# Issuing the final store from ScalarE in place of the sync engine

### What does this kernel compute?

```python
# x0: int32 (1024, 12500) of zeros and ones; W: float32 (12500, 16)
m = (x0 > 0).astype(W.dtype)
s = m @ W
q = m @ jnp.sum(W * W, axis=-1)
y = 0.5 * (jnp.sum(s * s, axis=-1) - q)      # float32 (1024,)
```

### Which lines change?

The store of `y` is issued by ScalarE's instruction stream instead of the sync engine's, and the wait for its landing behind the block moves with it. The semaphores, the values that are waited for, and the source and destination of the store stay as they are. The loads ahead of the block stay on the sync engine.

```diff
-        def end_store(sp):
-            sp.wait_ge(out_stored, 16)
+        def end_store(act):
+            act.wait_ge(out_stored, 16)
 
         with nc.Block() as block:
 
-            @block.sync
-            def _(sp):
-                sp.wait_ge(close_done, CLOSE_STEPS)
-                sp.dma_start(out, y[:, :]).then_inc(out_stored, 16)
+            @block.scalar
+            def _(act):
+                act.wait_ge(close_done, CLOSE_STEPS)
+                act.dma_start(out, y[:, :]).then_inc(out_stored, 16)
...
-        end_store(nc.sync)
+        end_store(nc.scalar)
```

### What does the profiler show before the change?

How to read it: one execution, slowest core, us unless ns; L and a number is a source line. 1 busy time by engine, 2 the same in 40 slices (tenths; PEclk the granted TensorE clock), 3 DMA queues, 4 the chain that set the end, 5 groups by cost and what they waited for, 6 DMA issues and landing times.

```text
span 126.5 us, 1938 instructions
## 1 busy us (share of the span) xinstructions
PE 40.2 (32%) x792; PEld 35.1 (28%) x792; DVE 50.7 (40%) x71; POOL 7.8 (6%) x18
## 2 busy tenths in 40 slices
PE   0000000150557800049300186000791620716453
PEld 0000000140447700048200175000680620705441
DVE  0005999751947600067100473000760801623563
POOL 0003000000000100000100004920000000000000
PEclk9999999999999995555865556855559555555555
DMA  5999999998989999999989898979989999999990
GB/s 139 408 489 423 409 311 311 302 259 190 245 190 236 199 236 199 208 227 199 236 190 245 181 254 181 254 154 219 249 186 218 218 218 225 214 201 204 207 189 2
DMA packets 2450, 29.81 MB, mean 236 GB/s; under 512 B 400, under 2 KB 912, under 8 KB 1296
## 3 DMA queue, kind: packets, MB, share of 16 engines
q0 software_dynamic: 2016, 22.28, 83.2%
q1 hardware_dynamic: 432, 7.50, 14.4%
HBM read 52.06 MB, written 0.00 MB: 411 GB/s over the span
## 4 chain that ended last, share of the span: by engine, by line
DMA 82%; PE 6%; DVE 6%; issue 2%; POOL 2%; DVEq 0%
DMA x_half<-x_dram 42%; DMA x_trunk<-x_dram 31%; DMA x_plain<-x_dram 8%; PE acc L284 6%; DVE masks L204 5%; POOL x_trunk L160 1%; DVE sums L254 1%; POOL x_half L142 0%; DVE mask_last L204 0%; DVE sums L264 0%; DVE halves L277 0%; DVEq L227 0%; DVEq L130 0%
## 5 line engine op out<-in xcount | busy, mean ns | idle before, releaser
L284 PE MATMUL acc<-wq_parts,masks 128*128 x755 | 38.0, 220 | 58.7 <-DVE masks L204 58.1
L284 PEld LDWEIGHTS acc<-wq_parts,masks 128*128 128x128 bf16 x755 | 33.6, 119 | 63.1 <-issue 62.6
L204 DVE TENSOR_SCALAR masks<-x_half 128x2048 bf16<-128x2048 bf16 x32 | 21.8, 693 | 43.6 <-DMA x_half<-x_dram 38.4
L204 DVE TENSOR_SCALAR masks<-x_trunk 128x1792 bf16<-128x1792 bf16 (+1 forms) x11 | 6.4, 604 | 13.5 <-DMA x_trunk<-x_dram 12.6
L204 DVE TENSOR_SCALAR masks<-x_plain 128x2048 bf16<-128x2048 int32 x6 | 7.0, 1224 | 4.7 <-DMA x_plain<-x_dram 4.1
L284 PE MATMUL acc<-wq_parts,mask_left 64*128 64x51 bf16 (+1 forms) x16 | 0.6, 216 | 24.2 <-DVE mask_left L204 24.2
L284 PEld LDWEIGHTS acc<-wq_parts,mask_left 64*128 64x128 bf16 (+1 forms) x16 | 0.4, 109 | 24.3 <-DVE wq_parts L201 24.2
L182 DVE CAST wq_parts<-x_plain 128x1584 bf16<-128x1584 f32 x1 | 1.8, 1803 | 11.0 <-DMA x_plain<-x_dram 11.0
L152 POOL DMA_DIRECT2D x_half<-x_dram x4 | 2.3, 566 | 58.6 <-DVE masks L204 47.8
L160 POOL DMA_DIRECT2D x_trunk<-x_dram x5 | 2.7, 556 | 0.0
L166 POOL DMA_DIRECT2D x_last<-x_dram x4 | 2.2, 592 | 0.0
(11 more groups left out here) (13 smaller groups left out, 3.2 us busy)
## 6 DMA issues: line engine op xcount, KB each, us to landing
x_half<-x_dram POOLq DMA_DIRECT2D x4, 3584.0 KB, 27.5
x_plain<-x_dram SPq DMA_DIRECT2D x1, 4096.0 KB, 30.0
x_plain<-x_dram SPq DMA_DIRECT2D x1, 3224.0 KB, 10.2
x_half<-x_dram POOLq DMA_DIRECT2D x1, 2048.0 KB, 20.2
x_trunk<-x_dram POOLq DMA_DIRECT2D x1, 1792.0 KB, 29.0
x_trunk<-x_dram POOLq DMA_DIRECT2D x1, 1344.0 KB, 34.3
x_trunk<-x_dram POOLq DMA_DIRECT2D x1, 896.0 KB, 38.0
x_trunk<-x_dram POOLq DMA_DIRECT2D x1, 448.0 KB, 39.7
```

Source lines behind the costliest of these rows:

```text
L204: return nc.vector.tensor_scalar(dst, src, 0.0, None, ALU.is_gt)
L284: return nc.tensor.matmul(acc[:, j, 0:PARTS * COLS], mask, weights, start=start, stop=stop, skip_group_check=True)
```

### How fast was the old version?

| | us |
|---|---|
| time, median of 3 runs | 127.95 (127.85 to 128.0) |
| time of the profiled execution | 127.96 |
| its span in the profile | 126.5 |
| VectorE busy | 50.7 (40%) |
| TensorE matmul busy | 40.2 (32%) |
| GpSimd busy | 7.8 (6%) |
| share of DMA in the chain that ended last | 82% |

### What was expected?

Only latency was taken to bound the kernel's tail; minus 0.03 us of wake-up and 1.4 us to landing on the sync engine, plus the same on ScalarE, sum to zero. Forecast 128.0 us, range 127.7 to 128.35 us.

### Did it help?

Run time stayed within half a per cent, up by 0.15%.

| | before | after |
|---|---|---|
| time, median of 19 runs, us | 127.91 (127.8 to 128.1) | 128.12 (127.99 to 128.41) |
| ratio after / before, 95% interval | | 1.0015 (1.0008 to 1.0021) |
| profiled execution, us | 127.96 | 128.12 |
| its span, us | 126.5 | 126.5 |
| time less span, us | 1.46 | 1.62 |

The change costs 128.12 - 127.91 = 0.21 us. That is small, but its interval is clear of 1. The two profiled executions have the same span, so most of the 0.21 us must be looked for outside it: what the time has beyond the span grows by 0.16 us in this pair. Spans are given to 0.1 us, so one excess is good to 0.05 us, and medians of many are used where there are many. Over the 19 runs after the change the median excess is 1.61 us; over 27 other runs of the kernel before it is 1.40 us.

A forecast was written before the change was run, and what follows sets the result against it.

The forecast's parts named there:

- only latency bounds the kernel at the end: From VectorE's last instruction, over at 125.02 us, to the span's end at 126.5: 1.45 us of store latency, none removed.
- the sync engine's freedom is worth nothing: Before the store the sync engine had waited 123.4 us for VectorE's result, so freeing it gains nothing.
- the sum is zero: At the store: minus 0.03 us wake-up and 1.4 us to landing on the sync engine, the same on ScalarE; same, 0.52.
- up to 0.43 had been allowed for: ScalarE's issue of the store might take 0.43 us against 0.35, adding 0.08 us, or 0.06%.
- a dearer first store on an unused queue: At ScalarE's store: a fetch for its unused queue adds 0.35 us, giving 128.3 us, slower by 0.27%; slower, chance 0.28.
- The fetch: At ScalarE's first store: a cost the sync engine's loads had paid for its queue, a quarter of 1.4 us, 0.35 us.
- the program might close sooner with the sync engine already through: At the program's end: faster by no more than the sync engine's 0.2 us wait at the block's end; faster, chance 0.2.

### Why the prediction held its range, and which term was missing

The measured cause, outright: the loss of 0.21 us (127.91 to 128.12 us, ratio 1.0015) comes from ScalarE being the last engine to finish, and about 0.17 us of it fall after the last instruction that the trace records. At the end of the program one semaphore changes nine times; eight of these changes are still to come behind the last instruction when that is ScalarE's, five when it is the sync engine's, and the ninth comes 0.449 us behind it in place of 0.281. I read this as a hand-over between the engines that the last one holds up. The rest, about 0.05 us, lies inside the span, between VectorE's last instruction and the end, and goes with ScalarE's issue of the store. With the wait behind the block alone moved to ScalarE, and the store left on the sync engine, the kernel took 128.04 us against 127.86 (ratio 1.0015, 1.0005 to 1.0024). With the store alone moved, and the wait left on the sync engine, it took 127.88 us (ratio 0.9998, 0.9989 to 1.0007). The two differences, 0.18 and 0.02 us, add up to the change's 0.21 within their accuracy.

Point by point:

- That only latency bounds the kernel at the end, and that the sync engine's freedom is worth nothing: right. After the change it waits 124.0 us at the end of the block, in place of 123.4 us for VectorE's result before, and the span stays 126.5 us.
- That the sum is zero, 1.4 us to landing taken off the sync engine and the same put on ScalarE: nearly right for the span. The issue took 0.37 us in place of 0.35, where up to 0.43 had been allowed for (half of 0.85 us for two loads; their own durations are 0.38 and 0.43 us). The tail from VectorE's last instruction to the end of the span grew from 1.588 to 1.634 us, and the runs with the store alone on ScalarE leave room for no more than 0.0007 x 127.86 = 0.09 us. The sum failed in what it left out. It ended with the span, and the time has 1.46 us beyond it in the profiled execution of before and 1.62 us after. That part was taken for fixed and isn't.
- That slower would mean a dearer first store on an unused queue, 0.35 us: refuted as the cause. ScalarE's own queue (q10 on the page after the change) was in use with the store alone on ScalarE too, and the time stayed at 127.88 us against 127.86. The fetch, and the quarter of the time to landing that it was to cost, were the author's estimate and no run shows them: the store lands 1.480 us after its issue in place of 1.443, 0.04 us later.
- That the program might close sooner with the sync engine already through, by at most the 0.2 us that it waits at the end of the block: near the right place, but priced by a wait inside the span, and with the wrong sign. The program closed later with every other engine that was tried as the last.

The forecast of 128.0 us with a range of 127.7 to 128.35 thus holds: 128.12 us lie inside it. In part that is luck, since the term for the end, 0.17 us, was missing, and the range had room for it on account of the 0.35 us for an unused queue, which the runs ruled out. The chance of 0.28 for slower was argued from that queue above all.

What the end costs, by the engine that carries out the last wait, the store on the sync engine in all of these:

| last wait on | time, us | beside it, before | median time less span, us | runs |
|---|---|---|---|---|
| sync engine | 127.86 and 127.88 | | 1.40 and 1.43 | 27 and 21 |
| VectorE | 127.98 | 127.88 | 1.52 | 11 |
| ScalarE | 128.04 | 127.86 | 1.56 | 11 |
| TensorE | 128.27 | 127.86 | 1.71 | 11 |
| GpSimd | 128.5 | 127.86 | 1.92 | 5 |

The medians of the spans lie between 126.4 and 126.6 us in all of these. A wait of ScalarE behind the block that was already satisfied at 125.6 us, with the sync engine still last, left the time at 127.94 us against 127.88 (ratio 1.0002, 0.9993 to 1.0011). So it is the order of finishing that costs, not the presence of the instruction.

What happens in that stretch can be read from the times at which semaphores change (the counters that the kernel raises with `then_inc` and waits for with `wait_ge`). The traces hold these times beyond the last instruction, up to 1.426 us behind it in the trace before the change and 1.597 us in the one after. The kernel's instructions name semaphores from 96 to 120 alone. Semaphore 2, which is none of them, changes nine times at the end of each of the eight profiled executions. Of the nine, these fall before the end of the span (negative) and behind it (us from the end of the span, one execution each, the store on the sync engine except in the last row):

| last wait on | 1st | 2nd | 3rd | 4th | 5th | 6th | 7th | 8th | 9th |
|---|---|---|---|---|---|---|---|---|---|
| sync engine (before) | -0.500 | -0.466 | -0.245 | -0.202 | 0.117 | 0.161 | 0.199 | 0.233 | 0.281 |
| VectorE | -0.514 | -0.479 | -0.259 | 0.155 | 0.178 | 0.283 | 0.322 | 0.356 | 0.403 |
| GpSimd | -0.510 | -0.475 | 0.551 | 0.595 | 0.618 | 0.723 | 0.762 | 0.796 | 0.843 |
| ScalarE | -0.509 | 0.118 | 0.157 | 0.201 | 0.224 | 0.329 | 0.368 | 0.403 | 0.449 |
| TensorE | 0.201 | 0.235 | 0.273 | 0.318 | 0.341 | 0.445 | 0.485 | 0.519 | 0.566 |
| ScalarE, which issues too (after) | -0.497 | 0.119 | 0.157 | 0.202 | 0.225 | 0.329 | 0.368 | 0.402 | 0.449 |

Towards the end of the nine, semaphores with numbers from 7 to 255 begin to change, from 0.238 to 0.844 us before the change of the kernel and from 0.338 to 1.015 us after it. Behind them semaphore 2 changes nine times more, from 1.068 to 1.426 us and from 1.239 to 1.597 us. The last of these changes is the last of all, and the time less the span of these executions is 1.43 and 1.61 us (with the spans to the nanosecond, 126.527 and 126.514 us). The two agree within 0.01 us in seven of the eight profiled executions and within 0.03 in the eighth. So this part of the time lies behind the span and not ahead of it.

The difference between the engines lies in the first nine changes of semaphore 2 (the same executions; us, in the last two columns from the end of the span):

| last wait on | changes of the nine before the end of the span | end of the span to the next change | from there to the ninth | ninth | last change of all |
|---|---|---|---|---|---|
| sync engine | 4 | 0.117 | 0.164 | 0.281 | 1.426 |
| VectorE | 3 | 0.155 | 0.248 | 0.403 | 1.556 |
| GpSimd | 2 | 0.551 | 0.292 | 0.843 | 1.991 |
| ScalarE | 1 | 0.118 | 0.331 | 0.449 | 1.595 |
| TensorE | 0 | 0.201 | 0.365 | 0.566 | 1.713 |

The second column reads as a hand-over in a fixed order: TensorE first, then ScalarE, GpSimd, VectorE and the sync engine, and four more steps after that. On this reading an engine that comes last holds up its own step and all behind it, and the counts bear it out: ScalarE leaves eight steps to be made after the last wait and the sync engine five. The third column then is the engine's own closing, from its last instruction to its step: as short on ScalarE (0.118 us) as on the sync engine (0.117), 0.43 us longer on GpSimd (whose step comes 0.58 us behind its last instruction in the execution before the change, too). From the ninth change to the last all take 1.145 to 1.153 us. After the change the ninth comes at 0.449 us, as with the wait alone on ScalarE. For the change itself this gives 0.449 - 0.281 = 0.17 us, and since the next change comes at 0.119 us in place of 0.117, practically all of it from the place in the order; with the 0.05 us of the tail inside the span that is 0.22 us, against 0.21 measured. Which engine makes which step is inferred from the counts, since the records name the semaphore alone.

No instruction's row shows these changes, and no run shows what they are for. What stays open besides is why the time from an engine's last instruction to the next change differs, from 0.117 us (sync engine) to 0.551 (GpSimd).

### What carries over to other kernels?

Leave the last wait of a program to the sync engine, whichever engine issues the last store: here the issue could move at a cost of less than 0.09 us, while the wait moved to other engines cost 0.1 (VectorE) to 0.64 us (GpSimd), of which 0.09 to 0.52 lay outside the span. When a time moves and the span doesn't, compare time less span over all runs before looking for a cause among the rows, and look for records behind the last instruction. A tail that moves from one engine to another isn't a zero sum by default: put the wait and the issue down as two terms, and try each alone.

### What did the runs show of the hardware that was not expected?

- The time beyond the recorded span depends on the engine that finishes last, from a median of 1.40 us (sync engine) to 1.92 us (GpSimd), with median spans of 126.4 to 126.6 us.
- At the end of the program one semaphore changes nine times, and the others begin to change when the ninth is near (0.238 us behind the span against 0.281 before the change); 4 of the nine are done before the end of the span if the sync engine comes last, 1 if ScalarE does, none if TensorE does, and the later the ninth comes (0.281, 0.449 and 0.566 us behind the span), the later the last change of all (1.426, 1.595 and 1.713 us).
- The first use of a second hardware queue for 4 KB costs no time that could be measured here (ratio 0.9998, 0.9989 to 1.0007), though the tail inside the span is 1.634 and 1.635 us in the two traces where ScalarE issues, against 1.588 before the change.
- TensorE's granted clock did not show in the span. In the profiled execution with the last wait on TensorE its mean was 0.918 of full speed, against 0.727 in the profile of before, and the span was no shorter; two further runs of the kernel before had a mean of 0.826 and spans of 126.4 us. The two profiles, before and with the wait on TensorE:

```profile
core 0: 126.5 us, clock 0.727
```

```profile
core 0: 126.7 us, clock 0.918
```
